# Bulk weight loads moved behind query tiles and rows of maxima in the DMA queue, and the high part of the first layer's turned output moved to ScalarE

### What is the reference?

```python
# layer 0, attention: 32 heads of 16, one shared key and value head, ALiBi, causal
q = (hidden_states @ Wq).reshape(b, s, 32, 16)
k, v = split(hidden_states @ Wkv)
scores = einsum('bqhd,bkd->bhqk', q, k) * scale + bias   # causal: -inf above the diagonal
out = einsum('bhqk,bkd->bqhd', softmax(scores), v).reshape(b, s, 512) @ Wo
# layer 0, linear with 16 adapters of rank 16
out = x @ W.T + bias + sum over e of coeffs[e] * scales[e] * (x @ A[e].T) @ Bf[e].T
# every block: x = x + layernorm(block(layernorm(x)))
# layer 1: grouped-query attention with rotary positions (32 heads of 128), then a gated FFN of 1376
```

### What does the change do?

- The loads of the linear weight (1 MB) and the output weight (1 MB) are issued inside the steps, after steps 3 and 5 of batch 0; rows of batch 3 go after step 7, rows of batch 2 and the adapters (2 x 0.5 MB) stay ahead of the steps but come behind query tiles 0 and 1. Waits follow with a semaphore each.
- Query tiles 2 and 3 are sent at steps 1 and 3 and placed at 5 and 7 (before: 1, 2 and 2, 5), in every batch.
- The gates are computed after step 4 (before: 0). The adapter products run at steps 6, 10, 11, 12 (before: 2, 6, 10, 12), with the banks exchanged. The splits of the output weight run at steps 11 to 14 on ScalarE and 12 to 15 on GpSimd (before: 1, 3, 5, 7 and 2, 4, 6, 8).
- In batch 0, VectorE takes the rest of query tile 3 at step 1 (before: 0).
- The high part of each turned output (16 copies, 128x256) is written by ScalarE between its two exponentials; VectorE still computes the low part.

```diff
-    x_in = [sem(f"x_in_{n}") for n in ("tile0", "tile1", "rest")]
-    kv_q0_in, q_x1_in, wo_in, wf_in, small_in = sems("kv_q0_in q_x1_in wo_in wf_in small_in")
+    x_in = [sem(f"x_in_{n}") for n in ("tile0", "tile1", "batch2", "batch3")]
+    kv_q0_in, q_x1_in, wo_in, wf_in, adapters_in, small_in = sems("kv_q0_in q_x1_in wo_in wf_in adapters_in small_in")
     w_hi, qkv_lo, out_lo = sems("w0_hi qkv0_lo out0_lo")
...
         sp.dma_start(X[:, BT:2 * BT, :], rows[:, BT:2 * BT, :]).then_inc(q_x1_in, 16)
-        sp.dma_start(wf_raw[:, :, :], tiled("wf0")).then_inc(wf_in, 16)
-        sp.dma_start(a_raw[:, :, :], tiled("a0")).then_inc(wf_in, 16)
-        sp.dma_start(bf_raw[:, :, :], tiled("bf0")).then_inc(wf_in, 16)
         send_q(sp, 0, 0)
         place_q(sp, 0, 0)
-        sp.dma_start(wo_raw[:, :, :], tiled("wo0")).then_inc(wo_in, 16)
         send_q(sp, 0, 1)
         place_q(sp, 0, 1)
-        for b in range(2, NB):
-            sp.dma_start(X[:, b * BT:(b + 1) * BT, :], rows[:, b * BT:(b + 1) * BT, :]).then_inc(x_in[2], 16)
+        sp.dma_start(X[:, 2 * BT:3 * BT, :], rows[:, 2 * BT:3 * BT, :]).then_inc(x_in[2], 16)
+        sp.dma_start(a_raw[:, :, :], tiled("a0")).then_inc(adapters_in, 16)
+        sp.dma_start(bf_raw[:, :, :], tiled("bf0")).then_inc(adapters_in, 16)
         for i in range(END):
...
                 place_q(sp, b + 1, 1)
-            if within(b) and s == 1:
-                send_q(sp, b, 2)
-            if within(b) and s == 2:
-                send_q(sp, b, 3)
-                place_q(sp, b, 2)
-            if within(b) and s == 5:
-                place_q(sp, b, 3)
+            if within(b) and s in (1, 3):
+                send_q(sp, b, 2 + s // 2)
+            if b == 0 and s == 3:
+                sp.dma_start(wf_raw[:, :, :], tiled("wf0")).then_inc(wf_in, 16)
+            if within(b) and s in (5, 7):
+                place_q(sp, b, 2 + (s - 5) // 2)
+            if b == 0 and s == 5:
+                sp.dma_start(wo_raw[:, :, :], tiled("wo0")).then_inc(wo_in, 16)
+            if b == 0 and s == 7:
+                sp.dma_start(X[:, 3 * BT:4 * BT, :], rows[:, 3 * BT:4 * BT, :]).then_inc(x_in[3], 16)
             ahead["sync"](sp, b, s)
...
             pool_q_lo(pl, b, 2 + s)
-        if b == 0 and s in (2, 4, 6, 8):
-            pool_wo_lo(pl, s // 2 - 1)
+        if b == 0 and s in (12, 13, 14, 15):
+            pool_wo_lo(pl, s - 12)
         if b == 1 and s in (2, 4, 6, 8):
...
         act.activation(q_stage[j % 2][:, 1, :], q_rest[j % 2][:, :], ACT.Copy).then_inc(q_mid, 1)
+
+    def act_oT(act, b, c):
+        act.wait_ge(oT_done, b * KD + c + 1)
+        if b:
+            act.wait_ge(wo_done, b * BT)
+        act.activation(fT[0][:, c, :], ps[5][:, TB:2 * TB], ACT.Copy).then_inc(oT_out, 1)
...
             act_exp(act, p, 0)
+        if within(b - 1) and s in (1, 5, 9):
+            act_oT(act, b - 1, (s + 3) // 4)
+        if within(b) and s == 13:
+            act_oT(act, b, 0)
+        if 0 <= p < STEPS:
             act_exp(act, p, 1)
-        if b == 0 and s in (1, 3, 5, 7):
-            act_wo_hi(act, s // 2)
+        if b == 0 and s in (11, 12, 13, 14):
+            act_wo_hi(act, s - 11)
         if b == 1 and s in (1, 3, 5, 7):
...
     def dve_oT(dve, b, c):
-
         n = b * KD + c + 1
-        dve.wait_ge(oT_done, n)
-        if b:
-            dve.wait_ge(wo_done, b * BT)
-        both = ps[5][:, TB:2 * TB]
-        dve.tensor_copy(fT[0][:, c, :], both).then_inc(oT_out, 1)
-        lo_part(dve, fT[0][:, c, :], fT[1][:, c, :], both, oT_out, 2 * n - 1, oT_out)
+        lo_part(dve, fT[0][:, c, :], fT[1][:, c, :], ps[5][:, TB:2 * TB], oT_out, 2 * n - 1, oT_out)
...
-        dve.wait_ge(wf_in, 48)
+        dve.wait_ge(adapters_in, 32)
         dve.tensor_tensor(gate_p[:, :], gate_w[:, 0, :], gate_w[:, 1, :], ALU.mult).then_inc(gates_done, 1)
...
+        if k == 0:
+            dve.wait_ge(wf_in, 16)
         dve.wait_ge(adapters_done, k + 1)
-        dve.tensor_tensor(wf_raw[:, k, :], ps[6 + k % 2][:, :], wf_raw[:, k, :], ALU.add).then_inc(w_eff_done, 1)
+        dve.tensor_tensor(wf_raw[:, k, :], ps[7 - k % 2][:, :], wf_raw[:, k, :], ALU.add).then_inc(w_eff_done, 1)
...
             dve_q(dve, b + 1, 2)
-        if within(b) and s == 0:
+        if within(b) and s == (0 if b else 1):
             dve_q(dve, b, 3)
-        if b == 0 and s in (3, 7, 11, 13):
-            dve_merge(dve, (3, 7, 11, 13).index(s))
+        if b == 0 and s in (7, 11, 12, 13):
+            dve_merge(dve, (7, 11, 12, 13).index(s))
         ahead["vector"](dve, b, s)
...
             ln3.moments(dve, (b - 1) * BT)
-        if b == 0 and s == 0:
+        if b == 0 and s == 4:
             dve_gates(dve)
...
             t = (s - 3) // 4
-            if b == 0 and t == 0:
-                dve.wait_ge(x_in[2], 16 * (NB - 2))
+            if t == 0:
+                dve.wait_ge(x_in[b + 2], 16)
             ln1.stats(dve, (b + 2) * BT + t, xrow(b + 2, t))
...
         for r in range(ER):
-            last = pe.matmul(ps[6 + k % 2][:, :], a_raw[:, r, k * P:(k + 1) * P], bf_raw[:, r, :], start=(r == 0), stop=(r == ER - 1))
+            last = pe.matmul(ps[7 - k % 2][:, :], a_raw[:, r, k * P:(k + 1) * P], bf_raw[:, r, :], start=(r == 0), stop=(r == ER - 1))
         last.then_inc(adapters_done, 1)
...
             pe_ffn(pe, b - 2, 0, s - 2)
-        if b == 0 and s == 2:
-            pe.wait_ge(q_rest_out, 3)
-            pe_merge(pe, 0)
         if within(b + 1) and s == 5:
...
             else:
-                pe.wait_ge(w_eff_done, 1)
+                pe.wait_ge(q_rest_out, 3)
             pe_kv(pe, b + 1, E0)
...
             pe.wait_ge(q_rest_out, JT + 1)
+            pe_merge(pe, 1)
+        if b == 0 and s == 11:
+            pe.wait_ge(q_rest_out, JT + 2)
             pe_merge(pe, 2)
...
             else:
-                pe.wait_ge(w_eff_done, 3)
+                pe.wait_ge(w_eff_done, 4)
             pe_q(pe, b + 1, 2)
...
             pe.wait_ge(xT_lo, BT + 2)
-            pe_merge(pe, 1)
+            pe_merge(pe, 0)
         if within(b + 1) and s == 9:
...
             else:
-                pe.wait_ge(w_eff_done, 2)
+                pe.wait_ge(w_eff_done, 1)
             pe_q(pe, b + 1, 1)
...
         if b == 0 and s == 12:
-            pe.wait_ge(q_rest_out, JT + 2)
+            pe.wait_ge(w_eff_done, 2)
             pe_merge(pe, 3)
...
             else:
-                pe.wait_ge(w_eff_done, 4)
+                pe.wait_ge(w_eff_done, 3)
             pe_q(pe, b + 1, 3)
```

### What does the profiler show before the change?

How to read it: one execution, slowest core, us unless ns; L and a number is a source line. 1 busy time by engine, 2 the same in 40 slices (tenths; PEclk the granted TensorE clock), 3 DMA queues, 4 the chain that set the end, 5 groups by cost and what they waited for, 6 DMA issues and landing times. The chain is left out here.

```text
span 1136.4 us, 23007 instructions
## 1 busy us (share of the span) xinstructions
PE 1062.6 (94%) x7400; PEld 922.2 (81%) x7400; DVE 716.9 (63%) x2246; ACT 644.0 (57%) x1504; POOL 639.8 (56%) x774
## 2 busy tenths in 40 slices
PE   4888898788999999999999999999999998999995
PEld 3556675577799999999999999999999876888884
DVE  5787878857566656666566665665666764344345
ACT  3487778847666575665665666656566654111112
POOL 2499889965644454463563464455446575544535
PEclk9799999889999999999999999999999999999998
DMA  7322222010101101110110110110010001111101
GB/s 240 92 80 86 74 73 67 22 57 1 38 1 57 37 18 40 37 55 0 37 55 0 37 55 0 37 55 14 23 55 2 1 1 56 56 32 52 55 1 74
DMA packets 28233, 50.38 MB, mean 44 GB/s; under 512 B 4211, under 2 KB 15361, under 8 KB 27267
## 3 DMA queue, kind: packets, MB, share of 16 engines
q1 hardware_dynamic: 27552, 49.26, 13.2%
q10 hardware_dynamic: 614, 0.29, 0.1%
HBM read 44.10 MB, written 5.24 MB: 43 GB/s over the span
## 5 line engine op out<-in xcount | busy, mean ns | idle before, releaser
L200 PE MATMUL bank<-XT_hi,w_hi 128*128 128x256 f32 x768 | 218.8, 285 | 0.0
L202 PE MATMUL bank<-XT_hi,w_lo 128*128 128x256 f32 x768 | 216.7, 282 | 0.0
L201 PE MATMUL bank<-XT_lo,w_hi 128*128 128x256 f32 x768 | 215.3, 280 | 0.0
L1751 ACT ACTIVATE prob<-prob,neg_max 128x128 f32<-128x128 f32 (+1 forms) x256 | 113.3, 445 | 58.1 <-DVE neg_max L1940 58.1
L200 PEld LDWEIGHTS bank<-XT_hi,w_hi 128*128 128x128 f32 x768 | 144.9, 189 | 0.0
L201 PEld LDWEIGHTS bank<-XT_lo,w_hi 128*128 128x128 f32 x768 | 144.7, 188 | 0.0
L202 PEld LDWEIGHTS bank<-XT_hi,w_lo 128*128 128x128 f32 x768 | 144.6, 188 | 0.0
L2136 POOL TENSOR_SCALAR prob<-prob,row_inv 128x128 f32<-128x128 f32 (+1 forms) x256 | 136.0, 550 | 1.0 <-DVE row_inv L1948 1.0
L2128 POOL TENSOR_TENSOR q_rot<-q_rot,sin 128x512 f32<-128x512 f32 x64 | 82.7, 1292 | 82.6 <-ACT q_rot L1718 82.6
L200 PE MATMUL bank<-wo_hi,oT_hi 128*128 128x512 f32 x256 | 106.3, 415 | 2.8 <-DVE q_sum L1916 2.1
L461 POOL TENSOR_TENSOR prob_lo<-prob,prob_hi 128x768 f16<-128x768 f32 x64 | 105.6, 1653 | 4.2 <-ACT prob_hi L619 4.1
(11 more groups left out here) (197 smaller groups left out, 3251.2 us busy)
## 6 DMA issues: line engine op xcount, KB each, us to landing
ffn_raw<-in_ffn_w_dram SPq DMA_DIRECT2D x11, 768.0 KB, 4.3
wo_raw<-in_wo_dram SPq DMA_DIRECT2D x8, 1024.0 KB, 4.8
w_raw<-in_w_dram SPq DMA_DIRECT2D x7, 1024.0 KB, 6.1
q_aug<-q_bounce SPq DMA_DIRECT2D x48, 128.0 KB, 2.6
w_raw<-in_w_dram SPq DMA_DIRECT2D x7, 512.0 KB, 4.1
q_bounce<-q_stage SPq DMA_DIRECT2D x16, 192.0 KB, 2.1
out_dram<-X SPq DMA_DIRECT2D x8, 256.0 KB, 2.0
X<-in_x_dram SPq DMA_DIRECT2D x3, 512.0 KB, 6.1
```

Source lines behind the costliest of these rows:

```text
L200: pe.matmul(out, lh, rh, start=first, stop=False)
L201: pe.matmul(out, lh, rl, start=False, stop=False)
L202: return pe.matmul(out, ll, rh, start=False, stop=last)
L1751: act.activation(prob[:, h, c0:c1], prob[:, h, c0:c1], ACT.Exp, bias=neg_max[:, h, qb:qb + 1], scale=-1.0, accum_out=row_sum[:, h, qb:qb + ...
```

### How fast was the old version?

| | before |
|---|---|
| time, median of 3 (lowest to highest) | 1139.91 us (1138.57 to 1140.88) |
| the profiled execution | 1138.22 us, span 1136.4 us, mean granted clock 0.98 |
| busy over the span | PE 94%, DVE 63%, ACT 57%, POOL 56% |
| first scores matmul | starts at 22.50 us |
| first low part of probabilities on POOL | starts at 47.74 us |
| 60 to 215 us, low parts of probabilities on POOL (L461) | 52 of 1647 ns |
| 16 high parts of turned outputs on DVE (L821) | median 420 ns, 66.5 to 250.3 us |
| 16 matmuls of the adapter product (L1029) | median 634 ns, 31.9 to 63.8 us |

### Faster or slower?

Change in run time: +0.23%.

The kernel became slower. Its median is 1143.4 us (1138.01 to 1147.05, 20 executions) against 1140.67 us (1138.51 to 1144.02, 20 executions) for the kernel before; the ratio is 1.0023, with a 95% interval of 1.0014 to 1.0033. The range of the prediction (1131.0 to 1142.0) does not hold the median.

The account below looks back on a forecast made before the run. The prediction took a chain of small start waits, then GpSimd, as bounding. Gains of 7.5 us less 3.8 (splits) and 0.5 (adapter product) gave 3.2 us off 1139.9: 1136.5 us, range 1131.0 to 1142.0.

Parts of the forecast that it names:

- neither bounds there, so I give them nothing: In GpSimd's busy stretch, moving the turned-output copies from VectorE (busy 9.27 of 10 us) to ScalarE (8.39) counts as zero.
- the way to the slow side: Start gains only 2 us, ScalarE waiting for turned outputs holds GpSimd up 2 us: about 1144 us; slower chance 0.18.
- The lead at the start: Before GpSimd's busy stretch: some 7.5 us gained from the query-copy stall, an adapter product and shorter queues (about 1 us).
- busy stretch: After the first low probability tile at 47.7 us, GpSimd works unbroken and bounds the kernel.
- a queue copy stuck behind the 1 MB load of the output weight: At the start, query tile 1's copy makes ScalarE wait 5.2 us and VectorE 4.8; removing most gains about 4 us.
- the adapter product: One adapter product leaves the start, where it cost TensorE 3.6 us; 2.5 us counted, since part is hidden.
- The payback on GpSimd: Three more low parts of the output weights enter GpSimd's busy stretch, costing 3 x 1.26 = 3.8 us.
- the adapter product moved into that stretch: The displaced adapter product falls into GpSimd's busy stretch, partly hidden by GpSimd, costing 0.5 us.
- without a break: After 47.7 us GpSimd works continuously: 9.90 of 10 us from 90 to 100, against 1.81 from 30 to 40.
- carried to the end because the second layer follows on: The net 3.2 us gained in the first layer stays through the second to the kernel's end, from 1139.9 us.

### Why was the prediction wrong?

The change moved bulk weight loads behind query tiles, one adapter product and the splits of the output weight to later steps, and the high part of each turned output from VectorE to ScalarE. I forecast 1136.5 us, 3 us faster than before; it measured 1143.4 us, a ratio of 1.0023 (1.0014 to 1.0033).

**The main cause of the slowdown: three copies in which ScalarE waits.** The failed step is "neither bounds there, so I give them nothing", said of the sixteen copies that went from VectorE to ScalarE. I weighed 16 copies of some 0.4 us against the busy shares and found room. What counted was what three of them wait for. In step 13 of batches 1, 2 and 3 the copy must wait for the end of the output projection of the batch before, and ScalarE now does this in front of an exponential that is ready: from 60 to 215 us ScalarE waits 7.0 us there in three waits, and its high parts of probabilities slip 2.1 to 2.3 us against the kernel before each time. With only these three copies put behind the high split of their step, still on ScalarE, the slips are gone and the kernel takes 1139.96 us, a ratio of 1.0002 (0.9992 to 1.0013): 0.21%, 2.4 us, from the place of three instructions. In the kernel before, the sixteen copies moved alone make it 1.0070 times slower (1147.82 us), with the same slips and with more time at half clock.

The three slips add to 6.5 us, of which part is regained in the steps behind each (after the first the difference to the kernel before goes from -1.89 back to -3.52 us within two steps), so that about 2.4 us are left in the time. The wait could be read ahead of time. From 60 to 215 us the kernel before has it on VectorE, in three copies:

```profile
DVE fT_hi L821 <- PE bank L202: 5.3, 3, 2.5
```

The prediction had named a hold-up of ScalarE by the turned outputs as part of the way to the slow side, at 2 us and within a chance of 0.18; that mechanism came. The rest of that way did not: it had the start gain only 2 us, and the start gained 5.6 us and more. That its 1144 us lies close to the 1143.4 us measured is therefore in part luck.

**The lead at the start: the size was about right, the reasons only in part.** I counted 7.5 us before the busy stretch. The first low part of probabilities came 5.6 us earlier than in the kernel before, the fourth 7.0 us. But I laid 4 us of it to a queue copy stuck behind the 1 MB load of the output weight. With that load alone put behind the copy, in the kernel before with late splits, ScalarE's wait fell from 5.0 to 2.3 us and the first low part came no earlier (0.90 us ahead of the kernel before, against 2.18 us with the load left in place); VectorE waited 2.5 us for rows of x instead, and the granted clock from 30 to 48 us was 0.70 against 0.81. And moving the splits of the output weight alone gives 3.8 us of lead by the fourth low part, of which I had counted only 1.2 us, one split of 1.26 us that had stood in the busy stretch before. How the other 3.2 us of the 7.0 divide between the adapter product (which I put at 2.5 us), the gates and the queue was not tried.

**The payback on GpSimd: smaller than charged.** I had 3 x 1.26 = 3.8 us for three splits, as the fourth stood in the busy stretch already. Between the sixth and the tenth low part the lead fell by 3.4 us, for all four; less the 1.2 us that the fourth gave back earlier, that is 2.2 us. The kernel with late splits alone lost the same 3.4 us, so the adapter product moved into that stretch, which I put at 0.5 us, shows no cost of its own. GpSimd was not "without a break" there. In the kernel before, GpSimd was busy 141.51 of 155 us, the last busy time of this window (the others are TensorE, its weight loads, VectorE and ScalarE):

```profile
60.00:215.00 155.00, 135.14 (x1404) 100.91 (x1400) 129.28 (x652) 125.50 (x234) 141.51 (x174) 0.99 0.25 73
```

Nor is it GpSimd's load alone: with the low parts computed by VectorE, the lead still fell by 2.2 us. The splits moved alone came out at 1.0005 (0.9994 to 1.0016). Start and payback together left the kernel after 4.0 us ahead at the 16th low part, against the 3.2 us that I had forecast: up to there the total held, though not each of its terms.

**That the lead is "carried to the end because the second layer follows on": this step failed too, and it is the larger part of the miss.** The forecast was a ratio of 0.9970 and the measured one is 1.0023, 0.53% apart. The three copies are 0.21% of that; the other 0.32%, some 3.6 us, is a lead that was there and did not arrive. Without any copy on ScalarE the rest of the change has a lead of 4.65 us at the 16th low part, but ends level: 1138.27 us, ratio 0.9999 (0.9980 to 1.0018). In its profile the lead of the high parts falls from 5.18 to 2.72 us around 85 us and from 2.98 to 1.39 us around 178 us, each time beside a stretch in which TensorE runs at 1.2 of 2.4 GHz. Its windows there, at granted clocks of 0.66 and 0.83 where the kernel before has 1.00 in both:

```profile
80.00:90.00 10.00, 7.90 (x71) 6.19 (x71) 5.12 (x27) 5.96 (x13) 8.59 (x10) 0.66 0.32 93
170.00:180.00 10.00, 7.74 (x59) 4.83 (x58) 7.29 (x37) 6.15 (x12) 9.90 (x13) 0.83 0.08 22
```

By the durations of its matmuls the kernel after has such stretches at 71 to 74 us and at 178 to 183 us that the kernel before does not have in its profile; both have one near 135 us and longer ones from about 220 us, at the end of the layer. Windows of the kernel before (us, busy by engine, granted clock, DMA share, GB/s):

```profile
170.00:200.00 30.00, 24.76 (x259) 17.40 (x258) 26.50 (x134) 25.07 (x46) 28.06 (x35) 1.00 0.21 64
200.00:260.00 60.00, 50.62 (x420) 39.24 (x419) 43.35 (x137) 39.33 (x72) 45.96 (x56) 0.89 0.11 37
```

and after:

```profile
170.00:200.00 30.00, 25.50 (x241) 17.96 (x240) 23.33 (x119) 23.19 (x44) 26.36 (x35) 0.89 0.17 49
200.00:260.00 60.00, 50.02 (x401) 37.66 (x402) 37.41 (x130) 38.45 (x73) 44.56 (x53) 0.80 0.13 44
```

The granted clock fell from 1.00 to 0.89 and from 0.89 to 0.80.

The times of single executions say the same. The median of the mean granted clock was 0.977 for the kernel before, 0.974 with all copies on VectorE and 0.971 for the kernel after. Executions of equal clock, 0.974, compare otherwise than the medians: 1141.58 to 1141.71 us before (3 executions), 1140.54 to 1141.30 us after (4), 1139.22 to 1139.93 us with the three copies later (3), 1136.39 to 1138.46 us with all copies on VectorE (5), and 1145.08 and 1146.02 us with the sixteen copies moved alone. These are few executions, from more than one session, and 0.001 of clock goes with about 1 us. As far as they go, at equal clock the change is not slower than the kernel before, and without its copies it is faster by 3 us or more, which is about the forecast; the loss goes with the lower clock. The clock is a part of what each execution does, so this does not show what lowers it.

TensorE had stood idle for 1.22 us and 1.07 us shortly before the stretch at 178 us, waiting for GpSimd's outputs and low parts. The Trainium skill, page "TensorE: Matmul & The Clock Gate", section "Part 1: The HAM clock gate", says that the clock is gated to half when the array has been idle and opened again by activity; by that rule more waits would mean more half-clock time. The rows agree in the level (0.63 against 0.39 us for one product of 128x512). That the waits bring the stretches on is not shown here, since an earlier start also changes where they fall; it stays open why the changed kernels have more of them.

### What carries over to other kernels?

- When an instruction moves to another in-order engine, look up what it waits for, and what stands behind it there, ahead of its duration. Thirteen copies of 0.38 us cost nothing that could be measured; three more had a wait of 2 us or more, and cost 0.21% between the exponentials and nothing behind them.
- A lead at the start of a chain is not a gain yet. Follow it through the steps, by the difference of the starts of one repeated instruction in the two traces, up to the stage that sets the end.
- Work moved out of the start of a kernel gains there, and may pay nearly as much where several engines are full; count both sides.

### What did the hardware show beyond that?

The time follows the mean granted clock of the execution closely. In the 20 executions of the kernel after, the one at 0.967 took 1147.05 us and the two at 0.975 took 1138.01 and 1138.82 us: 8 to 9 us over 0.008 of clock. In 29 executions of the kernel before, that at 0.972 took 1144.10 us and the seven at 0.978 took 1137.58 to 1139.41 us. The medians of the clock differ by kernel: 0.977 before, 0.971 after, 0.974 with all copies back on VectorE, 0.977 with late splits alone. So a difference of 2 or 3 us between two profiles, or two medians, should be set beside their granted clocks before it is put down to a wait. Whether two executions of one kernel differ in nothing but where the half-clock stretches fall is not shown, as one profile of each was kept.
